# Selective scan over two states at a time, with B and C rows spread by GpSimd

**Profile.** How to read it: one execution, slowest core, us unless ns; L and a number is a source line. 1 busy time by engine, 2 the same in 40 slices (tenths; PEclk the granted TensorE clock), 3 DMA queues, 4 the chain that set the end, 5 groups by cost and what they waited for, 6 DMA issues and landing times. The chain is left out here.

```text
span 737.2 us, 8940 instructions; the slowest of 8 cores (729.8 to 737.2 us)
## 1 busy us (share of the span) xinstructions
PE 632.1 (86%) x2278; PEld 334.0 (45%) x2278; DVE 643.4 (87%) x1463; ACT 410.1 (56%) x882; POOL 395.8 (54%) x168
## 2 busy tenths in 40 slices
PE   2999989999878768879779889898889789997897
PEld 2734444479554334334334344354344345453543
DVE  5999998359579999999999999999999999996732
ACT  2740113224337777777678678678678668761210
POOL 0180000000038987977988888878878878861100
PEclk9999999999898898688899999899999789999999
DMA  8222322158780024000000020200002200005301
GB/s 247 78 78 79 94 58 85 58 145 232 141 186 8 31 86 146 31 32 0 31 31 1 31 79 11 87 32 1 30 18 85 101 1 29 1 1 176 128 29 43
DMA packets 24740, 50.87 MB, mean 69 GB/s; under 512 B 5104, under 2 KB 12720, under 8 KB 24304
## 3 DMA queue, kind: packets, MB, share of 16 engines
q1 hardware_dynamic: 23968, 47.72, 21.7%
q10 hardware_dynamic: 720, 2.58, 1.2%
HBM read 48.40 MB, written 1.88 MB: 68 GB/s over the span
## 5 line engine op out<-in xcount | busy, mean ns | idle before, releaser
L910 POOL TENSOR_TENSOR drive<-du,raw_bc 128x1280 f32<-128x1280 f32 (+1 forms) x129 | 340.9, 2660 | 197.6 <-DVE du L926 162.1
L943 DVE TENSOR_TENSOR_SCAN state<-full_decay,s,drive 128x320 f32<-128x320 f32 x256 | 226.3, 884 | 0.1
L834 ACT ACTIVATE warm_decay<-span,a_par 128x320 f32<-128x320 f32 x256 | 135.6, 530 | 109.4 <-DVE s4T L936 97.3
L1074 PE MATMUL y_ps<-prod,ident 128*128 128x320 f32 x256 | 107.6, 510 | 38.9 <-DVE prod L949 38.8
L836 ACT ACTIVATE full_decay<-span,a_par 128x320 f32<-128x320 f32 x256 | 131.3, 513 | 0.0
L936 DVE SCALAR_TENSOR_TENSOR s4T<-warm_decay,drive 128x320 f32<-128x320 f32 x256 | 122.0, 476 | 5.5 <-ACT warm_decay L834 4.2
L594 PE MATMUL u_ps<-xnT,w_place 128*128 128x512 f32 (+1 forms) x304 | 114.5, 537 | 1.3 <-ACT raw_bc L277 1.2
L1074 PEld LDWEIGHTS y_ps<-prod,ident 128*128 128x128 f32 x256 | 44.3, 203 | 104.9 <-DVE prod L949 88.9
L1008 PE MATMUL dt_ps<-xnT,w_g_sb 128*128 128x320 f32 x256 | 91.5, 439 | 0.0
L594 PEld LDWEIGHTS u_ps<-xnT,w_place 128*128 128x128 f32 x304 | 54.5, 199 | 57.9 <-issue 54.2
L1032 PE MATMUL unit_ps<-w_place,u_all 128*128 128x512 f32 (+1 forms) x168 | 72.9, 604 | 0.0
(11 more groups left out here) (240 smaller groups left out, 759.0 us busy)
## 6 DMA issues: line engine op xcount, KB each, us to landing
w_place<-in_w_u SPq DMA_DIRECT2D x32, 512.0 KB, 3.8
w_g_sb<-in_w_g SPq DMA_DIRECT2D x16, 512.0 KB, 3.6
w_place<-in_w_out SPq DMA_DIRECT2D x4, 1280.0 KB, 9.2
w_place<-in_w_out SPq DMA_DIRECT2D x3, 1024.0 KB, 6.0
w_place<-in_rows ACTq DMA_DIRECT2D x4, 512.0 KB, 9.1
w_a_sb<-in_w_a SPq DMA_DIRECT2D x1, 2048.0 KB, 12.2
w_b_sb<-in_w_b SPq DMA_DIRECT2D x1, 2048.0 KB, 18.4
raw_bc<-bc_scr SPq DMA_DIRECT2D x4, 372.0 KB, 9.2
```

The source lines that it names most:

```text
L834: act.activation(warm_decay, span[:, c % 2, rest], ACT.Exp, scale=a_par[:, k:k + 1]).then_inc(wexp_ok, 1)
L910: pool.tensor_tensor(drive[:, k % RING_U:k % RING_U + many], du[:, c % 2].unsqueeze(1).broadcast_to([P, many, TOK]), b_bc[:, n:n + many], ...
L943: dve.tensor_tensor_scan(state[k % 2], full_decay[k % 2], drive[:, k % RING_U, WARM:], s0[:, k % N:k % N + 1], ALU.mult, ALU.add).then_inc ...
L1074: pe.matmul(y_ps, ident[:], prod[k % RING_C], start=False, stop=(n == N - 1)).then_inc(sum_ok, 1)
```

**Timings so far.**

- device time, median of 3: 743.05 us (738.75 to 765.32)
- profiled execution: 739.01 us, span of the slowest core 737.2 us
- VectorE (DVE) busy: 643.4 us, 87%
- ScalarE (ACT) busy: 410.1 us, 56%
- GpSimd (POOL) busy: 395.8 us, 54%
- TensorE (PE) busy: 632.1 us, 86%
- stretch 218 to 668 us (the scans): DVE 443.8 of 450 us, ACT 333.8, POOL 369.3, PE 384.7, granted clock 0.92
- stretch 204 to 218 us (before the first scan): DVE 10.4 of 14 us
- GpSimd's drive of two states (1280 columns): 2.66 us
- VectorE's two copies of one state's B and C from PSUM: 0.44 and 0.29 us
- idle of VectorE before the 256 warm sums: 5.5 us, 4.2 of it for ScalarE's warm decay

**Reference program.**

```python
D = 2048; N = 16; R = 64
dt, Bm, Cm = jnp.split(ssm_p, [R, R + N], axis=-1)      # each rms-normalised
delta = jax.nn.softplus(dt @ Wdt.T + dt_bias)
def step(state, xs):
    d_t, B_t, C_t, u_t = xs
    dA = jnp.exp(d_t[..., None] * A)
    state = dA * state + (d_t * u_t)[..., None] * B_t[:, None, :]
    y_t = jnp.einsum('bdn,bn->bd', state, C_t)
    return (state, y_t)
y = jnp.swapaxes(ys, 0, 1) + u * D_param
y = y * jax.nn.silu(gate)
return y @ W_out.T
```

**Patch.** Two states form a pair. Each pair has a stretch of 642 columns in PSUM (2 x (1 + 320), over two banks). ScalarE writes a zero into the first column of each half and the two full decays into the rest; the warm sum writes the starting state into the drive's first column. One scan over 642 columns then works in place: the zero decay makes it start afresh in the second half. One product covers 640 columns. The warm decay keeps one bank, into which the warm sum now writes its unused output. VectorE's order is scan(pair p), warm sum (2p + 3), product(pair p), warm sum (2p + 4). ScalarE's step sizes stand in other places of the loop, and the rows of B and C are spread by GpSimd's partition broadcast from staged rows, but for four states' late columns, which VectorE still copies.

```diff
...
     return t.rearrange("p (x t) -> p x t", x=2)
-def load_bc(eng, a, keep, first, last):
-    rows, slots = halves_of(a["bc_scr"]), slice(BC_LATE, WARM)
-    for g in range(first, last):
-        lo, hi = BC_FROM[g], (*BC_FROM[1:], N)[g]
-        for x in range(2):
-            eng.dma_start(keep["b_bc"][:, lo:hi, WARM * x + BC_LATE:WARM * x + WARM], rows[lo:hi, x, slots].partition_broadcast(P)).then_inc(keep["bc_ld"][g], DMA)
-        eng.dma_start(keep["c_bc"][:, lo:hi, slots], rows[N + lo:N + hi, 1, slots].partition_broadcast(P)).then_inc(keep["bc_ld"][g], DMA)
+def stage_bc(eng, b_rows, c_rows, stage, g, done):
+    n = slice(STAGED * g, STAGED * g + STAGED)
+    for rows, to in ((b_rows, stage[0]), (c_rows, stage[1])):
+        eng.dma_start(to[0:P:P // STAGED, g], rows[n]).then_inc(done, DMA)
...
+        EARLY_ROW = WARM - BC_LATE
+        stage = (room_r[:, 3 * TOK:3 * TOK + STAGED * 2 * EARLY_ROW].rearrange("p (g x t) -> p g x t", g=N // STAGED, x=2),
+                 swp0[:].rearrange("p h v -> p (h v)")[:, 0:STAGED * EARLY_ROW].rearrange("p (g t) -> p g t", g=N // STAGED))
         rms_w, warm_live, group = sb("rms_w", [RBC, 1]), sb("warm_live", [RBC, 1]), sb("group", [RBC, RBC])
         consts = sb("f_consts", [P, 2])
...
+                    for g in range(N // STAGED):
+                        stage_bc(sp, halves_of(ssmT[R:R + N])[:, :, BC_LATE:], ssmT[R + N:RBC, WARM + BC_LATE:], stage, g, st_ld)
                 for x in range(2):
                     if j == S4_AFTER[x] + RING_W:
                         store_s4(x)
                         load_s4(x)
-            sp.wait_ge(keep["bc_st"], DMA)
-            load_bc(sp, a, keep, 0, BC_FRONT)
         @block.scalar
         def _(act):
...
+            pool.wait_ge(st_ld, DMA * 2 * N // STAGED)
+            for n in range(N):
+                g, q = divmod(n, STAGED)
+                pool.partition_broadcast(halves_of(keep["b_bc"][:, n])[:, :, BC_LATE:], stage[0][32 * q:32 * q + 1, g])
+                pool.partition_broadcast(keep["c_bc"][:, n, BC_LATE:], stage[1][32 * q:32 * q + 1, g])
         @block.vector
         def _(dve):
...
-        RING_U, RING_C = 6, 4
+        RING_U, RING_C, PAIR = 4, 2, 2
+        PAIRS, AHEAD = N // PAIR, 2
         span = sb("span", [P, 2, WARM + WARM + FULL])
         rest, warm_step, step = slice(0, WARM), slice(WARM, 2 * WARM), slice(2 * WARM, 2 * WARM + FULL)
         both_steps = slice(WARM, WARM + TOK)
+        apart = sb("apart", [P, PAIR])
         sp_tmp = sb("sp_tmp", [P, TOK])
         du = sb("du", [P, 2, TOK])
-        drive = sb("drive", [P, RING_U, TOK])
-        s0 = sb("s0", [P, N])
+        PARTED = PAIR * (1 + FULL)
+        own_drive = sb("drive", [P, RING_U - 1, 2, PARTED])
+        drive = [own_drive[:, x] for x in range(RING_U - 1)] + [keep["w_place"][:, W_PLACE - 2 * PARTED:].rearrange("p (x t) -> p x t", x=2)]
+        drive_of = lambda p: drive[p % RING_U].rearrange("p x (n t) -> p x n t", n=PAIR)
+        warm_drive = lambda k: drive_of(k // PAIR)[:, 0, k % PAIR, 1:]
+        s0 = lambda k: drive_of(k // PAIR)[:, 1, k % PAIR, 0:1]
         s_gate = sb("s_gate", [P, FULL])
         d_diag = sb("d_diag", [P, 2, P])
         w_g, w_dt = sb("w_g_sb", [P, 2, KC, P]), keep["w_dt"]
         s4_room = s4T[:].rearrange("p k t -> p (k t)")
-        junk, g_sig = s4_room[:, 0:WARM], s4_room[:, WARM:WARM + FULL]
-        own_prod = sb("prod", [P, RING_C - 2, FULL])
-        prod = [s4_room[:, WARM + FULL:WARM + 2 * FULL], keep["w_place"][:, W_PLACE - FULL:]] + [own_prod[:, x] for x in range(RING_C - 2)]
+        g_sig = s4_room[:, 0:FULL]
+        own_prod = sb("prod", [P, PAIR, FULL])
+        prod = [s4_room[:, FULL:FULL + PAIR * FULL].rearrange("p (x t) -> p x t", x=PAIR), own_prod[:]]
+        pair_bank = [ps(f"pair{x}", [P, PAIR * 512]) for x in range(2)]
+        states = [bank[:, 0:PARTED] for bank in pair_bank]
         warm_decay = ps("warm_decay", [P, 512])[:, 0:WARM]
-        full_decay = [ps(f"full_decay{x}", [P, 512])[:, 0:FULL] for x in range(2)]
-        state_bank = [ps(f"state{x}", [P, 512]) for x in range(2)]
-        state = [bank[:, 0:FULL] for bank in state_bank]
+        by_state = lambda p: states[p % 2].rearrange("p (n t) -> p n t", n=PAIR)
         dt_ps = ps("dt_ps", [P, 512])[:, 0:FULL]
         g_ps = dt_ps
         y_bank = ps("y_ps", [P, 512])
...
-        BC_RING = 4
-        bc_ps = lambda n: (y_bank, *state_bank, unit_ps)[n % BC_RING if n < BC_ACT else BC_RING - 1]
+        bc_mm, bc_cp, bc_pl, st_ld = sem("bc_mm"), sem("bc_cp"), sem("bc_pl"), [sem(f"st_late{g}") for g in range(N // STAGED)]
+        bc_ps = lambda n: (y_bank, pair_bank[1][:, 0:512], pair_bank[1][:, 512:], unit_ps)[n]
         late = slice(0, BC_LATE)
-        b_part = lambda n: (halves_of(b_bc[:, n])[:, :, late], halves_of(bc_ps(n)[:, 0:2 * BC_LATE]))
-        c_part = lambda n: (c_bc[:, n, late], bc_ps(n)[:, 2 * BC_LATE:3 * BC_LATE])
-        BC_COPY = {2 * x + 1: n for x, n in enumerate(range(BC_ACT, N))}
-        BC_SPREAD = {2 * x: n for x, n in enumerate(range(BC_ACT, N)) if x}
-        SPANS_AT, GATE_AT = 10, N - 1
+        b_part = lambda n: halves_of(b_bc[:, n])[:, :, late]
+        c_part = lambda n: c_bc[:, n, late]
+        stage = (keep["w_place"][:, 0:STAGED * 2 * BC_LATE].rearrange("p (g x t) -> p g x t", g=N // STAGED, x=2),
+                 keep["w_place"][:, STAGED * 2 * BC_LATE:STAGED * 3 * BC_LATE].rearrange("p (g t) -> p g t", g=N // STAGED))
+        BC_AFTER = {n: range(BC_FIRST + n - 2, BC_FIRST + n) for n in range(2, N - BC_FIRST + 2, 2)}
+        SPANS_AT, GATE_AT = 8, N - 1
...
-            def factors(k):
-                c = k // N
+            def factors(p):
+                c = p // PAIRS
                 act.wait_ge(r_ok, c + 1)
-                need(act, warm_ok, k)
-                act.activation(warm_decay, span[:, c % 2, rest], ACT.Exp, scale=a_par[:, k:k + 1]).then_inc(wexp_ok, 1)
-                need(act, scan_ok, k - 1)
-                act.activation(full_decay[k % 2], span[:, c % 2, step], ACT.Exp, scale=a_par[:, k:k + 1]).then_inc(fexp_ok, 1)
-            def copy_bc(n):
-                act.wait_ge(bc_mm, n + 1)
-                for to, values in (b_part(n), c_part(n)):
-                    act.copy(to, values).then_inc(bc_cp_act, 1)
+                for x in range(PAIR):
+                    k = PAIR * p + x
+                    need(act, warm_ok, k)
+                    act.activation(warm_decay, span[:, c % 2, rest], ACT.Exp, scale=a_par[:, k:k + 1]).then_inc(wexp_ok, 1)
+                    if x == 0:
+                        need(act, prod_ok, p - 1)
+                    if p == 1:
+                        act.wait_ge(bc_cp, 2 * BC_COPIED)
+                    if x == 0:
+                        act.copy(by_state(p)[:, :, 0], apart[:])
+                    act.activation(by_state(p)[:, x, 1:], span[:, c % 2, step], ACT.Exp, scale=a_par[:, k:k + 1]).then_inc(fexp_ok, 1)
             def unit_out(j):
...
             for part in ("x", "abs", "exp", "ln"):
                 for half in (FULL_SLOTS, WARM_SLOTS):
                     step_sizes(part, half, 0)
             diagonal(0)
-            factors(0)
+            for p in range(AHEAD):
+                factors(p)
             for c in range(DC):
                 for n in range(N):
                     k = N * c + n
-                    if k + 1 < STEPS:
-                        factors(k + 1)
-                    if k in BC_COPY:
-                        copy_bc(BC_COPY[k])
+                    if n % PAIR == 0 and k + AHEAD * PAIR < STEPS:
+                        factors(k // PAIR + AHEAD)
                     if c + 1 < DC:
                         for at, part in enumerate(("x", "abs", "exp", "ln")):
-                            for half, order in ((FULL_SLOTS, (1, 2, 5, 7)), (WARM_SLOTS, (3, 4, 6, 8))):
+                            for half, order in ((FULL_SLOTS, (1, 1, 3, 5)), (WARM_SLOTS, (3, 3, 5, 6))):
                                 if n == order[at]:
                                     step_sizes(part, half, c + 1)
...
+            def spread_bc(n):
+                g, q = divmod(n, STAGED)
+                pool.wait_ge(st_ld[g], 2 * DMA)
+                pool.partition_broadcast(b_part(n), stage[0][32 * q:32 * q + 1, g]).then_inc(bc_pl, 1)
+                pool.partition_broadcast(c_part(n), stage[1][32 * q:32 * q + 1, g]).then_inc(bc_pl, 1)
+            for n in range(BC_COPIED, BC_FIRST):
+                spread_bc(n)
             for c in range(DC):
                 for n in range(N):
                     k = N * c + n
                     if n == 0:
                         pool.wait_ge(du_ok, c + 1)
-                    if c == 0 and n in BC_FROM:
-                        pool.wait_ge(keep["bc_ld"][BC_FROM.index(n)], 3 * DMA)
                     many = 1 if k < 2 else 2
                     if many == 2 and n % 2:
                         continue
```

(160 more changed lines are left out.)

2 lines of the change are left out of this document (removed).

**Outcome.** Change in run time: +13.1%.

The changed kernel took 835.76 us, the median of 4 runs (829.7 to 842.0), against 753.25 us of the kernel before in the runs set beside it: 1.1305 times as long, 95% interval 1.1073 to 1.1538. Some executions of either kernel run in a slower state of the chip, and the ratio leaves them out: it compares 842.0, 829.7 and 841.1 us with 738.8 and 743.1 us. The prediction was 764 us, at most 788.

A forecast was written before the change was run, and what follows sets the result against it. VectorE was taken to set the pace in the scan part. 743 us, less 23 saved by pairing, plus 48 of added waits on ScalarE, with the front at 0, gave about 768, shaded to 764 us, range 728 to 788.

The forecast's parts named there:

- what the spreads cost: Before and around the first pairs: GpSimd makes 32 early and 24 late spreads at 0.6 to 1 us each.
- the front: Before the first scan: VectorE loses eight copies of 0.72 us, GpSimd gets spreads; net 0 to plus 8 us, taken as 0.
- The gate's wait: Each chunk: gate's last exponential ends near 3.4 us, VectorE wants it at 1.5; 1.8 us a chunk added.
- The warm sums' waits: Scan part: warm sums have no slack behind ScalarE, step sizes come two and three at a time; 1.2 us a chunk added.
- The saving: VectorE's scans and products: pairing removes fixed time, 0.18 us a pair, 128 pairs, 23 us saved.
- the hidden fixed time: VectorE's scans and products: starts stand about 0.09 us closer than busy times, so half the fixed time is hidden already.
- Slower: Whole kernel: the changed kernel takes longer than before; chance 0.60.

**Why the prediction was wrong.**

**The main cause.** The kernel took 1.13 times as long above all because GpSimd changes back and forth between partition broadcasts and ordinary products seven times at the start of the scans, and stands still 5.8 to 7.3 us each time, 45.3 us in all, while VectorE waits for the drives (54.7 us). With the 24 late broadcasts left in but all put ahead of the first product the kernel took 1.054 times the kernel before, and with none of them 1.045. In two kernels that both have the gate's operations one pair earlier, on one and the same chip, the late broadcasts made a difference of 46 us. Three broadcasts of 0.29 us each, put between the products of the kernel before, made it 27 us longer.

**The step that failed: what the spreads cost.** The prediction counted 32 early and 24 late spreads (GpSimd's partition broadcasts of B and C rows) at 0.6 to 1 us each, a price that no row or run had shown, and, against the copies that VectorE no longer makes, took the sum of the front as 0, at most plus 8 us. The price of one was right or even high (0.45 to 0.8 us for nearly all). What it left out is the price of going from one kind of instruction to the other. The first chunk ended 52.6 us later. The Trainium skill's page "GPSIMD Engine Reference", section "Instruction dispatch", says that the first call to freshly loaded kernel code on GpSimd costs about 6 us more, seen as a gap after MODIFY_POOL_CONFIG. If each of the seven changeovers counts as such a first call, an estimate from that figure is 42 us. The trace agrees, with MODIFY_POOL_CONFIG at every changeover and gaps of 5.8 to 6.0 us into the broadcasts, and shows 6.7 to 7.3 us for the way back to an ordinary product. That code is loaded each time is not shown by it.

**The gate's wait: right in kind, somewhat too large.** Foreseen was that the gate's last exponential stands behind the four exponentials of its pair and that VectorE loses 1.8 us in each chunk, 29 us in all. It loses 1.45 us, 21.9 us in all. With the gate's operations one pair earlier, and no late broadcasts, the kernel was 16.4 us faster than without that, and not by the whole wait, as part of the wait moved to TensorE's sums.

**The warm sums' waits: right in kind, too large.** Foreseen were 1.2 us a chunk, 19 us in all, from step sizes that come in twos and threes. An undisturbed chunk shows 0.31 us before a warm sum and 0.25 before the step sum, half of that. Over the 15 chunks the two waits came to 11.1 + 3.6 = 14.7 us, where the kernel before had 3.0 us.

**Missing from the sum: the output unit's copy.** The same rule as for the gate, that whatever ScalarE does after a pair's exponentials now waits for four of them instead of two, was not applied to its copy of an output unit, a part of the output product that TensorE makes between the sums. TensorE waits for that copy before the next unit, about 4 us at the longest, works at a low granted clock just after (0.76 in the 14 us around one such stop, 1.00 before it), and its sums come late. Put ahead of the exponentials, the copy brought 19.7 us, and the 15 chunks after the first fell from 429.8 to 410.0 us.

**The saving: right in kind, somewhat too large.** Foreseen were 0.18 us a pair, 23 us. In an undisturbed chunk of the changed kernel with its waits taken off, 28.77 - 1.45 - 0.31 - 0.25 = 26.76 us stand against 27.84 before: 1.08 us a chunk, 17 us. The scan gave it all: its slot, the time from its start to the next instruction's, went from 2 x 0.79 to 1.41 us. The product gave nothing: its slot is 0.80 us for a pair and was 0.40 for one state. In that the prediction erred when it spread the hidden fixed time evenly over both. Of a pair's two warm sums, the one behind the scan takes a slot of 0.39 us and the one behind the product 0.42, against 0.40 before.

**How the terms stand together.** Price of the late broadcasts 46 us, gate 16, unit copy 20, and then 0.9965 of the kernel before with all three gone: the pairing itself is worth 2.6 us at the end, since the first chunk still ends 4.9 us later (254.1 against 249.2 us) and 7.2 us of waits for the warm decay are left. The three costs come to 82 us on chips where the kernel before takes 742 us, with the 2.6 us taken off about 1.107; the changed kernel measured 1.13, with an interval from 1.107. In the profiled execution the rest stands at the end of core 5. From the first chunk's end to the last two chunks it took 382.7 us, and the kernel without late broadcasts, whose code is the same there, 384.0. The last two chunks took 70.9 us at a granted clock of 0.78, against 61.4 at 0.94 without the late broadcasts and 64.8 at 0.86 on core 0 of the changed kernel; the output part took 78.7 us at 0.78, against 71.0 and 70.0 at 0.93. That is 17 us, and the times go with the granted clock. What lowered the clock on core 5 stays open: no run varied it alone.

**The balance.** The prediction's sum was -23 for the pairing, +29 for the gate, +19 for the warm sums and 0 for the front, 768 us, shaded to 764. The runs give +46 for the late broadcasts, +16 for the gate, +20 for the unit's copy, and -3 for all the rest. Slower was foreseen, and the gate's wait was one right reason for it, but 66 of the 82 us come from the two things that were not in the sum.

**What to carry to other kernels.**

- Count changeovers of GpSimd between partition broadcasts and ordinary products, not only the instructions: group all broadcasts together and put the change where nobody waits. Here each change cost 5.6 to 7.7 us, as much as ten broadcasts of the late columns or more.
- When two iterations are merged into one, every small operation that stood behind one iteration's work on an in-order engine now stands behind two. List all of them (here the gate, the unit's copy, the step sizes) with their consumers, and move those whose result another engine is waiting for ahead of the merged work.
- A fixed cost that is already hidden by overlap can't be saved by merging; read the distance between starts and not the duration. Here the merged product lasted 0.82 us against 2 x 0.49, and saved nothing between starts.

**What the runs showed of the hardware.**

- A change from a product to a partition broadcast on GpSimd took 5.6 to 6.3 us and back 6.7 to 7.7 us, even for a broadcast of 16 numbers that took 0.29 us.
- Where a product of 320 columns reads a state in PSUM, two of them take no longer than one of 640: slots (start to next start) of 0.40 and 0.80 us. For the scan, whose decays and states stand in PSUM as well (the drive in SBUF), one slot of 642 columns took 1.41 us and two of 320 took 1.58.
- After 3.90 us in which TensorE stood still, four sums of 320 columns took 2.50 us, against 1.24 and 1.34 at other times around them, and the granted clock of the 14 us around was 0.76 after 1.00. After a stop of 1.79 us four took 1.34 us, at 1.00.
- While GpSimd made its early broadcasts, VectorE's six convolution steps of 262 columns took 3.53 us instead of 2.50 (core 6, before and during the broadcasts; operands in SBUF):

```profile
197.60 2.50 DVE L556 SCALAR_TENSOR_TENSOR u_all<-raw_bc,conv_w,u_all 128x262 f32<-128x262 f32 x6
...
203.22 3.53 DVE L556 SCALAR_TENSOR_TENSOR u_all<-raw_bc,conv_w,u_all 128x262 f32<-128x262 f32 x6
```
